# Building a graph's adjacency from one run of 128 edges per four destinations

## The edit

The windows become one run of 128 edges per 4 destinations. Edges are loaded in overlapping rows of 128 that begin every 32 edges, each piece of 32 by a transfer of its own. A group's row is found by comparing (`less`, then `row_no`), and its fields are picked out for all 630 groups by products with a one-hot of the row, so that they land with edges on partitions. VectorE then makes the one-hot matrices of 18 groups with one comparison each; a unit of 6 groups fills one bank and is stored by one copy. GpSimd's part of the loop is gone, and the loops over groups are written out.

```diff
-    G, CAP = 32, 6
-    UG = 4
-    NG = UG * (-(-N // (UG * G)))
+    G, GR = 4, 32
+    UG, SU = 6, 3
+    BG = UG * SU
+    NG = BG * (-(-N // (BG * G)))
+    NU = NG // UG
     ND = NG * G
-    COMB = NT * G
+    US = NT * G
...
# loading
+                for a in range(0, P, GR):
+                    sp.dma_start(raw_[:, 0:EB - 1, a:a + GR],
+                                 e[a:a + rows * GR].rearrange("(b p e) -> p b e", p=P, e=GR)) \
+                        .then_inc(S["edges_loaded"], 16)
...
# GpSimd: the loop over the groups is removed (value_load, window, match, bval)
# ScalarE
-            with act.Fori(0, NG // UG - 1) as j:
-                for b in range(UG):
-                    store(j * UG + b, b, True)
...
+            for n in range(NU):
+                act.wait_ge(S["counts_done"], n + 1)
+                nc.scalar.copy(AT[:, :, n * UG * G:(n + 1) * UG * G].rearrange("p s (g d) -> p s g d", d=G),
+                               ps[n % 4][:, 0:UG * US].rearrange("p (g s d) -> p s g d", g=UG, s=NT)) \
+                    .then_inc(S["counts_stored"], 1)
...
# VectorE, among the k and v products
+            def window_pairs():
+                dve.wait_ge(S["fields_done"], 3)
+                for h in range(2):
+                    g_ = slice(h * HG, (h + 1) * HG)
+                    nc.vector.tensor_tensor(inside[:, g_], ps[6 + h][:, 0:HG], group[:, g_], ALU.is_equal) \
+                        .then_inc(S["inside_ready"], 1)
+                for h in range(2):
+                    g_ = slice(h * HG, (h + 1) * HG)
+                    nc.vector.tensor_copy(pair_u[:, g_, :], ps[h][:, 0:HG].unsqueeze(2).to_broadcast([P, HG, 2])) \
+                        .then_inc(S["pair_ready"], 1)
...
# VectorE, the build
-                    for k in range(BA, CAP):
-                        nc.vector.tensor_scalar(onehot_d[:, b % 2, k - BA, :], iota_b[:, :],
-                                                bval[:, b, k:k + 1], None, ALU.is_equal)
-                    for k in range(CAP):
-                        ins = nc.vector.tensor_scalar(onehot_u[:, b % 2, k, :], iota_u[:, :],
-                                                      window[:, b, 0, k:k + 1], None, ALU.is_equal)
+            def halves(ap, count):
+                return ap.rearrange("p (n o) -> p n o", o=2).unsqueeze(1).to_broadcast([P, BG, count, 2])
...
+            for n in range(NG // BG):
+                if n >= 2:
+                    dve.wait_ge(S["counts_done"], (n - 1) * SU)
+                g_ = slice(n * BG, (n + 1) * BG)
+                for hot, iota, pair, w in ((onehot_u, iota_u, pair_u, US), (onehot_a, iota_a, pair_a, P)):
+                    nc.vector.tensor_tensor(hot[:, n % 2].rearrange("p g (n o) -> p g n o", o=2),
+                                            halves(iota[:, :], w // 2),
+                                            pair[:, g_, :].unsqueeze(2).to_broadcast([P, BG, w // 2, 2]),
+                                            ALU.is_equal).then_inc(S["hot_ready"], 1)
# TensorE, among the k and v products, then the build
+                if t == FT:
+                    pe.wait_ge(S["row_hot"], EB)
+                    pe.wait_ge(S["edge_fields"], 8)
+                    for bank, f in ((0, edge_u), (4, edge_a), (6, edge_g)):
+                        for h in range(2):
+                            for b in range(EB):
+                                ins = nc.tensor.matmul(ps[bank + h][:, 0:HG], f[:, b, :],
+                                                       less[:, b, h * HG:(h + 1) * HG],
+                                                       start=(b == 0), stop=(b == EB - 1))
...
+            for n in range(NU):
+                if n % SU == 0:
+                    pe.wait_ge(S["hot_ready"], 2 * (n // SU + 1))
+                if n >= 4:
+                    pe.wait_ge(S["counts_stored"], n - 3)
+                for i in range(UG):
+                    g = n % SU * UG + i
+                    ins = nc.tensor.matmul(ps[n % 4][:, i * US:(i + 1) * US], onehot_a[:, n // SU % 2, g, :],
+                                           onehot_u[:, n // SU % 2, g, :], start=True, stop=True)
+                ins.then_inc(S["counts_done"], 1)
```

More of the change, by code:

```diff
@@ L49, in graph_layer_kernel @@
     LAYERS = 3
-    G, CAP = 32, 6
-    UG = 4
-    NG = UG * (-(-N // (UG * G)))
-    BA = 3
+    G, GR = 4, 32
[3 more added lines that the diff above has]
+    NU = NG // UG
     ND = NG * G
-    COMB = NT * G
-    CB = COMB // 2
+    US = NT * G
     ET = -(-E // P)
-    EB = -(-ET // P)
     EL = E - (ET - 1) * P
-    ETP = ET + CAP + 1
+    ER = (E - P) // GR + 2
+    EB = -(-ER // P)
+    NGP = -(-NG // 64) * 64
+    HG = NGP // 2
     CW = 512
@@ L167, in build @@
             return rz[:, cut2[0] - n32:cut2[0]]
[L169 to L194, removed]
@@ L196, in graph_layer_kernel @@
-        wd32 = Wd[:, :, :, :].rearrange("p a k n -> p (a k n)")
[L197 to L202, removed]
@@ L203, in graph_layer_kernel @@
-        fields2 = wd32[:, EB * P:2 * EB * P].rearrange("p (b e) -> p b e", b=EB)
+        onehot_u = build(2 * BG * US // 2).bitcast(FP16).rearrange("p (b g n) -> p b g n", b=2, g=BG)
+        onehot_a = build(2 * BG * P // 2).bitcast(FP16).rearrange("p (b g n) -> p b g n", b=2, g=BG)
+        iota_u = sb("iota_u", [P, US], FP16)
+        iota_a = sb("iota_a", [P, P], FP16)
+        group = sb("group", [P, NGP], FP16)
+        begin = sb("begin", [P, NGP], FP16)
+        row_no = sb("row_no", [P, EB], F32)
@@ new lines, in graph_layer_kernel @@
+        first = sb("first", [P, EB], F32)
+        start = begin
+        inside = sb("inside", [P, NGP], FP16)
+        pair_u = sb("pair_u", [P, NGP, 2], FP16)
+        pair_a = sb("pair_a", [P, NGP, 2], FP16)
+        squares = sb("squares", [P, KH * D], F32)
+        iota_i = early(NGP).bitcast(I32)
+        sraw, draw, f_i, f_j = (early(EB * P).bitcast(I32).rearrange("p (b e) -> p b e", b=EB) for _ in range(4))
+        edge_g = early(EB * P // 2).bitcast(FP16).rearrange("p (b e) -> p b e", b=EB)
@@ L206, in graph_layer_kernel @@
+        assert cut[0] <= NT * ND // 2
+        y1 = EB * NGP // 2
+        less = yp32[:, 0:y1].bitcast(FP16).rearrange("p (b g) -> p b g", b=EB)
+        edge_u = yp32[:, y1:y1 + EB * P // 2].bitcast(FP16).rearrange("p (b e) -> p b e", b=EB)
+        edge_a = yp32[:, y1 + EB * P // 2:y1 + EB * P].bitcast(FP16).rearrange("p (b e) -> p b e", b=EB)
+        wd32 = Wd[:, :, :, :].rearrange("p a k n -> p (a k n)")
         xg = at32[:, 0:(L + 1) * 3 * GW].rearrange("p (t n) -> p t n", t=L + 1)
@@ L241, in graph_layer_kernel @@
         att_done att_copied att_bn att_stats att_std att_rstd att_n att_added bf_added
-        raw_set dve_step first_ready less_done starts_sum starts_done fields_tr table_done
-        fields_f
-        window_set match_ready bval_ready ohu_ready away_done oha_ready counts_done counts_stored
+        raw_set dve_step first_ready less_done starts_sum start_lo start_ready row_hot edge_fields fields_done
+        inside_ready pair_ready hot_ready counts_done counts_stored
         cnt_done inv_a inv_done some_done
@@ L264, in graph_layer_kernel @@
         XT = -(-(NT - 1) // (LAYERS + 1))
-        FT = 13
+        ST, FT = 8, 12
         block = ctx.enter_context(nc.Block())
@@ L348, in _ @@
             for raw_, e in ((sraw, src), (draw, dst)):
[L349 to L357, removed]
+                rows = (EB - 1) * P
+                for a in range(0, P, GR):
+                    sp.dma_start(raw_[:, 0:EB - 1, a:a + GR],
+                                 e[a:a + rows * GR].rearrange("(b p e) -> p b e", p=P, e=GR)) \
+                        .then_inc(S["edges_loaded"], 16)
+                    sp.dma_start(raw_[0:ER - 1 - rows, EB - 1, a:a + GR],
+                                 e[a + rows * GR:a + (ER - 1) * GR].rearrange("(p e) -> p e", e=GR)) \
+                        .then_inc(S["edges_loaded"], 16)
+                sp.dma_start(raw_[ER - 1 - rows:ER - rows, EB - 1, :],
+                             e[E - P:E].rearrange("(p e) -> p e", p=1)).then_inc(S["edges_loaded"], 16)
             Ws = (W0, W1, W2)
             for l in range(LAYERS + 1):
-                if l == 0:
-                    sp.wait_ge(S["fields_tr"], 9)
                 if l >= 2:
@@ L414, in _ @@
                 .then_inc(S["iota_ready"], 1)
-            nc.gpsimd.iota(iota_i, [[1, COMB]], base=0, channel_multiplier=0).then_inc(S["iota_ready"], 1)
+            nc.gpsimd.iota(iota_i, [[1, NGP]], base=0, channel_multiplier=0).then_inc(S["iota_ready"], 1)
             pool.wait_ge(S["iota_ready"], 6)
-            nc.gpsimd.tensor_scalar(iota_u[:, :], iota_i, 1.0, 0.0, ALU.mult, ALU.add) \
+            nc.gpsimd.tensor_scalar(begin[:, :], iota_i, float(G), 0.0, ALU.mult, ALU.add) \
                 .then_inc(S["iota_ready"], 1)
-            nc.gpsimd.tensor_scalar(iota_b[:, :], iota_i[:, 0:P], -1.0, -1.0, ALU.mult, ALU.add) \
```

(174 more changed lines are left out.)

## The computation

```python
def _edge_conv(x, src, dst, W, b):
    m = jnp.concatenate([x[dst], x[src] - x[dst]], axis=-1) @ W + b
    s = jax.ops.segment_sum(m, dst, num_segments=N)
    cnt = jax.ops.segment_sum(jnp.ones((dst.shape[0],), m.dtype), dst, num_segments=N)
    return s / jnp.maximum(cnt, 1.0)[:, None]
...
xn = _layernorm(x)
x = x + _L0_gnn_ref(xn, edge_index, ...) + _L0_mix_ref(xn[None], ...)[0]
x = x + _L0_ffn_ref(_layernorm(x)[None], ...)[0]
```

## Baseline

| what | value |
|---|---|
| time, median of 3 (lowest to highest) | 1600.81 us (1598.53 to 1601.23) |
| span of the profiled execution | 1598.5 us |
| PE busy | 1425.4 us (89%) |
| DVE busy | 893.9 us (56%) |
| ACT busy | 573.1 us (36%) |
| POOL busy | 158.3 us (10%) |

### Profiler output for the unedited kernel

How to read it: one execution, slowest core, us unless ns; L and a number is a source line. 1 busy time by engine, 2 the same in 40 slices (tenths; PEclk the granted TensorE clock), 3 DMA queues, 4 the chain that set the end, 5 groups by cost and what they waited for, 6 DMA issues and landing times.

```text
span 1598.5 us, 38781 instructions
## 1 busy us (share of the span) xinstructions
PE 1425.4 (89%) x13438; PEld 1032.1 (65%) x13438; DVE 893.9 (56%) x3041; ACT 573.1 (36%) x2036; POOL 158.3 (10%) x359
## 2 busy tenths in 40 slices
PE   5888866666799999999998999999999999999997
PEld 2465334433344444444456699999999999999995
DVE  5576888888463322241243366666655555555555
ACT  2343377777200110020004744444433333333331
POOL 0030166666100000000000000000000000000000
PEclk9889999999999999999999955555565666656665
DMA  3100000000000000000001000000000000000001
GB/s 106 40 1 1 14 0 0 0 0 0 1 1 1 7 7 0 0 1 0 0 0 40 1 0 0 0 1 0 0 1 2 0 0 0 0 1 0 0 0 66
DMA packets 12727, 11.63 MB, mean 7 GB/s; under 512 B 2148, under 2 KB 12420, under 8 KB 12676
## 3 DMA queue, kind: packets, MB, share of 16 engines
q1 hardware_dynamic: 12676, 10.97, 2.2%
HBM read 8.41 MB, written 2.56 MB: 7 GB/s over the span
## 4 chain that ended last, share of the span: by engine, by line
PE 63%; DVE 14%; POOL 8%; issue 7%; ACT 6%; POOLq 3%; DMA 0%; DVEq 0%; ACTq 0%
PE bank L1376 16%; PE bank L1320 15%; PE bank L1388 12%; PE bank L1141 9%; POOL work L453 4%; DVE Yp L1069 3%; PE bank L1364 3%; PE bank L1340 3%; ACT Yp L651 2%; POOL work L449 2%; POOLq L444 2%; ACT Yp L642 2%; PE bank L1264 1%; PE bank L1218 1%; DVE Yp L1075 1%
## 5 line engine op out<-in xcount | busy, mean ns | idle before, releaser
L1376 PE MATMUL bank<-AT,ident 128*128 (+1 forms) x1878 | 437.4, 399 | 1.2 <-DVE AT L1049 1.2
L1376 PEld LDWEIGHTS bank<-AT,ident 128*128 128x128 f32 x1878 | 387.8, 300 | 1.7 <-DVE AT L1049 1.7
L1388 PE MATMUL bank<-Yp,rz 128*128 128x32 f16 x5952 | 296.2, 189 | 26.1 <-DVE Yp L1075 19.0
L1388 PEld LDWEIGHTS bank<-Yp,rz 128*128 128x128 f16 x5952 | 278.9, 107 | 44.8 <-DVE Yp L1075 29.7
L1320 PE MATMUL bank<-AT,Yp 128*128 (+1 forms) x1200 | 261.5, 379 | 7.5 <-issue 3.6
L1320 PEld LDWEIGHTS bank<-AT,Yp 128*128 (+1 forms) x1200 | 117.1, 98 | 153.6 <-issue 15.6
L1069 DVE TENSOR_TENSOR_SCAN Yp<-Yp 128x128 f32<-128x128 f32 x312 | 132.6, 425 | 142.9 <-ACT Yp L645 133.1
L642 ACT ACTIVATE Yp<-bank 128x64 f32<-128x64 f32 x312 | 71.4, 229 | 313.7 <-PE bank L1388 313.7
L1388 PE MATMUL bank<-Yp,Wd 128*128 128x32 f16 x2208 | 175.4, 186 | 0.0
L1388 PEld LDWEIGHTS bank<-Yp,Wd 128*128 128x128 f16 x2208 | 150.2, 105 | 0.0
L921 DVE TENSOR_SCALAR rz<-iota_u,work 128x640 f16<-128x640 f16 x480 | 148.8, 380 | 0.0
(11 more groups left out here) (194 smaller groups left out, 1541.4 us busy)
## 6 DMA issues: line engine op xcount, KB each, us to landing
out<-X SPq DMA_DIRECT2D x4, 512.0 KB
X<-in_x SPq DMA_DIRECT2D x3, 640.0 KB, 6.0
Wcat<-in_L_gnn_Wf SPq DMA_DIRECT2D x4, 256.0 KB, 3.1
AT<-in_L_mix_Wqkv SPq DMA_DIRECT2D x1, 768.0 KB, 8.4
Wcat<-in_L_gnn_W SPq DMA_DIRECT2D x3, 256.0 KB, 2.8
Wd<-in_L_gnn_W SPq DMA_DIRECT2D x3, 256.0 KB, 4.2
X<-in_x SPq DMA_DIRECT2D x1, 512.0 KB, 8.4
out<-X SPq DMA_DIRECT2D x1, 384.0 KB
```

The source lines that it names most:

```text
L1376: nc.tensor.matmul(ps[2 * g + u % 2][:, 0:GW], ident[:, :], row[:, g * GW:(g + 1) * GW], start=True, stop=False, skip_group_check=True)
L1388: ins = nc.tensor.matmul(bank[:, o:o + CH], w[:, k, col(b)], h[:, u % 2, k * CH:(k + 1) * CH], start=False, stop=last and k == KH - 1, ski ...
```

## Forecast, written ahead of the run

The adjacency build was taken as a ring of waits among engines, not one full engine, to be replaced by VectorE's batches. Sum: 1,600.8 - 143 (build) + 3 (tables) - 5 (narrower width), about 1,456 us, range 1,446 to 1,482.

## Measured

The changed kernel took 54,116.42 us (median of 4 runs, 54,111.71 to 54,120.85) against 1,599.67 us before: a ratio of 33.83, 95% interval 33.78 to 33.88.

A forecast was written before the change was run, and what follows sets the result against it.

The forecast's parts named there:

- that the dense path goes on running: Whole kernel: the exact flag stands, so the edge-by-edge path does not run; chance of slower 0.03.
- whether 128 edges hold four destinations: Strongest way to slower: a run of 128 edges fails to hold some group of four destinations, so the flag falls.
- The price of the slow path: Edge-by-edge path, run if the exact flag falls: over 10,000 us.
- The build: Adjacency stage before the degree products: 35 VectorE batches, about 75 us plus 4 us, 143 us less.
- adjacent pairs of 16-bit operands halve the price of a comparison: VectorE's comparisons in the build: about 2.1 us a batch, not 4.0; without halving, about 1,522 us in all.
- filling and draining: Start and end of the adjacency stage: 4 us on top of about 75 us.
- both keep up: Build: TensorE's products and ScalarE's three stores, 1.7 us a batch, keep pace with VectorE's 2.1 us.
- TensorE's own term: Build: 18 products of 80 columns a batch take 0.75 us, with some more for the weights.
- The tables: Tables for the build, moved into the k and v products: longer VectorE pieces and 24 products cost 3 us.
- Behind the build: Aggregation products after the build: 240 products lose 40 of 512 columns, 4 to 7 us less in all.
- the narrower chunk: Aggregation products: padded width falls from 2,560 to 2,520, saving 4 to 7 us.

## Review

### Why the prediction was wrong

**The main cause.** The changed kernel fills 82 unused rows of destinations with 0, and its count of the rows that begin below a group takes them in. So 624 of the 625 groups look for their edges 82 rows, or 2,624 edges, too late and find none. The degree sum is 80 and not 42,500, the flag falls, and the path that goes edge by edge makes 6,660 rounds of up to 128 edges each. Taking 83 in place of 1 off the count, with the fill left at 0, gave 1,466.34 us, so it is the count that the fill spoils. With 4096 as the fill, and nothing else changed, the kernel took 1,463.24 us in place of 54,116.42 us.

**The step that failed: that the dense path goes on running.** The prediction summed the dense path (1,456 us, range 1,446 to 1,482) and gave 0.03 to the slow one. It looked for the failure in the wrong place: it named the slow path, but asked whether 128 edges hold four destinations. They do, since with the other fill the flag stands. The line that mattered was a changed constant in the setup, the fill of `1 << 20` replaced by 0, in the same diff, but not among the lines quoted from it ahead of the prediction, and it was not followed to its use. The kernel before, with its slow path forced, took 54,628.59 us, which shows that this path alone is the loss.

**The price of the slow path had no row behind it.** The prediction said "over 10,000 us". As a bound that held, but the path cost about 52,650 us (54,116.42 less 1,463.24). A tile with a gather costs 9.0 us in the trace, because its loads, gather and products run one after another on single buffers: the next load waits for TensorE.

**The build: right.** The prediction had 35 batches of about 2.1 us, which it rounded to 75 us, if adjacent pairs of 16-bit operands halve the price of a comparison. With the fill of 4096, VectorE starts the comparison of 1,440 elements at 207.37 us, that of 2,304 at 208.19 us and the next batch at 209.45 us: 2.08 us a batch. The 864 elements between the two sizes cost 0.44 us, 0.51 ns each, half of the one ns an element that was read before on 32-bit data. That reading came from one row, 384 elements in 557 ns, with a guess for the start-up; a second row of the kernel before bears it out, as 128 more elements take 134 ns more, 1.05 ns each:

```profile
L749 DVE TENSOR_TENSOR Wd<-Wd,Wcat 128x512 f32<-128x512 f32 x1 | 0.7, 691 | 0.0
```

The Trainium skill, "VectorE: DVE Perf Modes", section "What auto-detection actually checks", says that an operation with two tensor sources reaches the mode of twice the rate, and none above it, if every tensor is 16-bit with a step of one; the trace agrees (0.51 against 1.05 ns), here with operands repeated over the outer dimensions. From the first comparison to the degree products are 75.4 us, against 222.1 us before: 146.8 us less where 143 us had been said, as the 4 us allowed for filling and draining were hardly needed. TensorE waits 28.1 us for VectorE and ScalarE 24.1 us for TensorE, so both keep up, as forecast. TensorE's own term was low, though it stayed hidden: 0.75 us a batch with "some more for the weights" was said, and its 630 products were busy 47.8 us, 1.37 us a batch.

**The tables: mis-sized, 3 us said, 16.1 us measured.** The build starts at 207.37 us and not at 191.31 us. The prediction counted 24 products of 320 columns, as if the edges still lay in 3 blocks, and took VectorE's 24.4 us of waiting there for slack. But in that stage TensorE sets the pace: in the kernel before it was busy for all 20.00 us from 40 to 60 us. Rows that begin every 32 edges make 11 blocks, so there are 88 products (22, 44 and 22 in the groups), 15.5 us of TensorE, and 4.2 us of its waits for VectorE's comparisons on the same 11 blocks; the products that they replace took 1.9 us. The 44 alone took 9.1 us, where each 22 took 3.2 us: from 62 to 71 us, after TensorE had waited 3.2 us, the granted clock was 0.67.

**Behind the build: right.** From the degree products to the end are 1,180.1 us against 1,185.1 us: 5.0 us less, where 4 to 7 us were said for the narrower chunk. It is two terms: from the first aggregation product to the first product of the recurrence about 6.6 us less (469.6 against 476.3 us), and 1.5 us more in the degree products, 23.2 against 21.8 us of TensorE, which the prediction did not have.

These terms are read from the two traces, so they add up of themselves. The test is the sum that was stated beforehand, 1,456 us, against 1,463.24 us with the other fill. It came out 7 us low, with 13 us too little for the tables and 4 us too much for the build partly cancelling. The sum of the dense path was sound; which path runs was not.

### What to carry to other kernels

Where a kernel has a guarded fast path, find first what sets the guard, and follow every constant and fill value in the diff to it: no term of a sum matters as much as which branch runs. Rows that only fill a block up are data for every count and comparison over the block, and the value that is neutral for one use need not be for another. When edges are loaded in overlapping rows, count the blocks anew before products over them are priced: here a step of 32 in place of 128 made 11 of 3.

### What the runs showed of the hardware that was not expected

During the new build TensorE's granted clock is 0.52 on average, where the old build had 0.99. It is the lower of its two levels (1.2 of 2.4 GHz): 0.58 from 208 to 230 us and 0.50 from 230 to 283 us. From 196 to 208 us it was 1.00, with products of 512 columns; the new build's products have 80 columns, the old one's had 320. The windows of the trace, for the run with the fill of 4096 and then for the kernel before (columns: stretch, length, busy us and instructions of PE, PEld, DVE, ACT and POOL, clock, DMA share, GB/s):

```profile
208.00:280.00 72.00, 46.39 (x612) 40.20 (x612) 72.00 (x70) 49.87 (x101) 0.00 (x0) 0.52 0.02 6
283.00:310.00 27.00, 23.29 (x102) 10.21 (x101) 8.94 (x18) 0.00 (x0) 0.00 (x0) 0.94 0.00 1
```

```profile
196.00:410.00 214.00, 142.87 (x947) 86.54 (x945) 184.83 (x708) 167.16 (x471) 133.13 (x313) 0.99 0.00 0
```

In the build itself no cost shows, as VectorE is busy for all 72 us and TensorE for 46 us. The degree products behind it begin at the low clock: it was 0.76 from 283 to 290 us and then 1.00, and the 100 products took 23.2 us, against 21.8 us in the kernel before, where the clock was 1.00 throughout.

The Trainium skill, "TensorE: Matmul & The Clock Gate", section "What's actually happening", says that the clock has these two levels and that recent activity decides which is granted. The two levels are in this trace. The busy share that the profile shows does not tell them apart here: TensorE was busy for 64% of the stretch with the low clock (46.39 of 72 us) and for 67% of the old build (142.87 of 214 us). What in the new build lets the clock fall is not shown.
